# MoE stages rebuilt: gates broadcast by DMA, split down product three experts behind, three banks for the up product

### Which function is being tuned?

```python
x = x + 0.5 * ffn(ln(x))      # MoE: "moe0"
x = x + attention(ln(x))      # causal, 16 heads: "attn"
x = x + 0.5 * ffn(ln(x))      # the same MoE weights: "moe1"
x = x + 0.5 * tree_ffn(ln(x)) # "tree0"
x = x + mixture(ln(x))        # "mix"
x = x + 0.5 * tree_ffn(ln(x)) # "tree1"

def ffn(x):                   # 8 experts, 2 chosen for a token, 1 shared expert
    scores = softmax(x @ router_w)
    chosen = top_k(scores + expert_bias, 2)
    return swiglu(x, sw1, sw2, sw3) + sum(scores[e] * swiglu(x, w1[e], w2[e], w3[e]) for e in chosen)

def swiglu(x, w1, w2, w3):
    return (silu(x @ w1) * (x @ w3)) @ w2
```

### What was edited?

The gates, transposed to rows, are written to DRAM and read back by DMA, each row spread over all partitions, into the space of the tree weights; VectorE reads them there. The selection products and their constant are gone. The down product becomes three float32r products of a split weight and a split hidden value: ScalarE makes the high half of the hidden value (`hidden_high`), GpSimd the low one (`hidden_low`), and TensorE does the product three experts later. The up product goes round three banks, Silu output and hidden value round four buffers. The steps of the router and of the layer norm move to other experts. The weights of later phases are split in pieces, the high half on ScalarE, the low one on GpSimd, between the experts of `moe1`. The router's exponential stays an activation on ScalarE. The start of attention's preparation moves to later experts, and the load of the second half of its first slots waits for the last down product of `moe0`.

```diff
+LAG = 3
+        down_hi = sb("down_hi", [P, NX, P], F32R)
+        down_lo = sb("down_lo", [P, NX, P], F32R)
-        sel = sb("sel_s", [P, NE, P], F32R)
+        gates = [tin[:, e % 2, (e // 2) * L:(e // 2 + 1) * L].bitcast(F32) for e in range(NE)]
+        g_rows = nc.dram_tensor("g_rows", (2, NB, NE, L), F32, kind="Internal").ap()
+        UP_BANKS = 2, 3, psG
...
+            def gates_out(m, b):
+                n, sM = NB * m + b, S[f"moe{m}"]
+                sp.wait_ge(sM["gT"], b + 1)
+                sp.dma_start(g_rows[m, b], gT[0:NE, :]).then_inc(s_g, 16)
+                sp.wait_ge(s_g, 16 * (n + 1))
+                for k in range(NE // 2):
+                    if b:
+                        sp.wait_ge(sM["sg"], NE * (b - 1) + 2 * k + 2)
+                    elif m:
+                        sp.wait_ge(S["moe0"]["sg"], NE * NB)
+                    rows = g_rows[m, b, 2 * k:2 * k + 2].unsqueeze(0).to_broadcast([P, 2, L])
+                    sp.dma_start(tin[:, :, k * L:(k + 1) * L].bitcast(F32), rows).then_inc(s_G[k], 16)
...
+                if b == 0 and half:
+                    sp.wait_ge(S["moe0"]["down"], NX * NB)
...
+                    def hidden_low(b, i):            # GpSimd
+                        j = NX * b + i
+                        pool.wait_ge(s["h_hi"], j + 1)
+                        pool.wait_ge(s["down"], at_least(j - LAG + 1))
+                        nc.gpsimd.tensor_tensor(node_lo[j % LAG], h_s[:, j % 4, :], node_hi[j % LAG].bitcast(F32), ALU.subtract).then_inc(s["h_lo"], 1)
...
-                        pool.wait_ge(s_raw["tin"], 16)
-                        split_weights("tin", tin_hi[:], tin_lo[:], raw[:, 0:NCH * P].rearrange("p (a b) -> p a b", a=NCH))
-                        pool.wait_ge(s_tout, 16)
-                        split_weights("tout", tout_hi, tout_lo, tout)
-                        if p < n_phases - 1:
-                            rstd_of(NB * (p + 1))
-                        pool.wait_ge(s_raw["mixw"], 16)
-                        split_weights("mixw", mix_hi[:], mix_lo[:], raw[:, 0:10 * P].rearrange("p (a b) -> p a b", a=10))
...
+                    def hidden_high(b, i):           # ScalarE
+                        if i < 0:
+                            if b == 0:
+                                return
+                            b, i = b - 1, NX - 1
+                        j = NX * b + i
+                        act.wait_ge(s["h"], j + 1)
+                        act.wait_ge(s["down"], at_least(j - LAG + 1))
+                        copy(node_hi[j % LAG], h_s[:, j % 4, :]).then_inc(s["h_hi"], 1)
...
-                            act.wait_ge(s["h"], NX * b + max(i - 1, 0))
-                            nc.scalar.activation(act_s[:, i % 2, :], bank[:, i % 2, :], ACT.Silu).then_inc(s["silu"], 1)
+                            act.wait_ge(s["h"], at_least(j - 3))
+                            nc.scalar.activation(act_s[:, j % 4, :], bank[:, j % 2, :], ACT.Silu).then_inc(s["silu"], 1)
+                            hidden_high(b, i - 1)
...
-                                dve.wait_ge(s["bc_ps"], NE * b + i)
-                                V.tensor_tensor(a, a, bank[:, psG, :], ALU.mult).then_inc(s["sg"], 1)
+                                dve.wait_ge(s_G[(i - 1) // 2], 16 * (NB * (p // 2) + b + 1))
+                                V.tensor_tensor(a, a, gates[i - 1], ALU.mult).then_inc(s["sg"], 1)
                                 dve.wait_ge(s["sg"], NE * b + i)
                             dve.wait_ge(s["up_ps"], j + 1)
-                            V.tensor_tensor(h_s[:, i % 2, :], a, bank[:, 2 + i % 2, :], ALU.mult).then_inc(s["h"], 1)
+                            dve.wait_ge(s["h_lo"], at_least(j - 3))
+                            V.tensor_tensor(h_s[:, j % 4, :], a, bank[:, UP_BANKS[j % 3], :], ALU.mult).then_inc(s["h"], 1)
...
-                pe.wait_ge(sM["h"], NX * b + max(i - 1, 0))
-                three(bank[:, 2 + i % 2, :], up_hi[:, 2 * i + 1, :], up_lo[:, 2 * i + 1, :], b).then_inc(sM["up_ps"], 1)
+                pe.wait_ge(sM["h"], at_least(j - 2))
+                three(bank[:, UP_BANKS[j % 3], :], up_hi[:, 2 * i + 1, :], up_lo[:, 2 * i + 1, :], b).then_inc(sM["up_ps"], 1)
...
-                        mm(bank[:, psO, :], down[:, i, :], h_s[:, i % 2, :], start=(i == 0), stop=(i == NX - 1)).then_inc(s["down"], 1)
+                        mm(bank[:, psO, :], down_hi[:, i, :], node_hi[j % LAG], start=(i == 0), stop=False)
+                        mm(bank[:, psO, :], down_lo[:, i, :], node_hi[j % LAG], start=False, stop=False)
+                        pe.wait_ge(s["h_lo"], j + 1)
+                        mm(bank[:, psO, :], down_hi[:, i, :], node_lo[j % LAG], start=False, stop=(i == NX - 1)).then_inc(s["down"], 1)
...
                                 expert(s, b, i)
-                            if i:
-                                pe.wait_ge(s["gT"], b + 1)
-                                pe.wait_ge(s["sg"], NE * b + i - 1)
-                                mm(bank[:, psG, :], sel[:, i - 1, :], gT[:, bass.ds(b * L, L)], start=True, stop=True).then_inc(s["bc_ps"], 1)
-                                down_mm(b, i - 1)
+                            down_mm(NX * b + i - LAG)
```

More of the change, by code:

```diff
@@ L229, in macaron @@
         attT = yT
-        tout_hi, tout_lo = (QS[:, 4 * i:4 * i + 4, :].rearrange("p a (c d) -> p (a c) d", c=4) for i in range(2))
-        node_hi = [KS[:, i, :] for i in range(4)]
-        node_lo = [KS[:, 4 + i, :] for i in range(4)]
+        tout_hi, tout_lo = (t[:, 0:4, :].rearrange("p a (c d) -> p (a c) d", c=4) for t in (QS, KS))
+        node_hi, node_lo = ([t[:, 4 + i, :] for i in range(4)] for t in (KS, QS))
+        gates = [tin[:, e % 2, (e // 2) * L:(e // 2 + 1) * L].bitcast(F32) for e in range(NE)]
         vpad = v_aug[:].rearrange("p t h e -> p (t h e)")[:, 0:L + 2 * PADV]
@@ L248, in macaron @@
         s_down = sem("down_loaded")
+        s_g = sem("gates_in_dram")
+        s_G = [sem(f"gates_loaded_{k}") for k in range(NE // 2)]
         s_tout = sem("tout_loaded")
@@ L259, in macaron @@
         y_sb, y_ps = sem("y_in_sbuf"), sem("y_token_major")
-        w_hi = {k: sem(k + "_hi_ready") for k in ("up", "attw")}
-        w_ready = {k: sem(k + "_split") for k in ("up", "router", "sel", "attw", "tin", "mixw", "path", "tout")}
+        w_hi = {k: sem(k + "_hi_ready") for k in ("up", "attw", "down", "tin", "tout", "mixw")}
+        w_ready = {k: sem(k + "_split") for k in ("up", "router", "down", "attw", "tin", "mixw", "path", "tout")}
         setup_v, setup_p = sem("vector_setup"), sem("pool_setup")
@@ L312, in macaron, with weight_pieces @@
         A = PHASES.index("attn")
+        PIECES = {"tin": 4, "tout": 4, "mixw": 3, "down": 1}
+        def weight_pieces(name, k):
+            if name == "down":
+                return (*(t[:].rearrange("p a b -> p (a b)") for t in (down_hi, down_lo)), down_raw)
+            if name == "tin":
+                c = slice(k * L, (k + 1) * L)
+                return tin[:, 0, c], tin[:, 1, c], tin_raw[:, c]
+            if name == "tout":
+                return QS[:, k, :], KS[:, k, :], work[:, (16 + k) * L:(17 + k) * L]
+            c = slice(k * L, min((k + 1) * L, 10 * P))
+            return mix_w[:, c], mix_w[:, 10 * P + c.start:10 * P + c.stop], raw[:, c]
         def before_of(b):
@@ L430, in _, with body @@
                 s = S[ph]
[L431 to L434, removed]
-                    if p < n_phases - 1:
[L436 to L441, removed]
+                if ph.startswith("moe"):
+                    def hidden_low(b, i):
[3 more added lines that the diff above has]
+                        nc.gpsimd.tensor_tensor(node_lo[j % LAG], h_s[:, j % 4, :], node_hi[j % LAG].bitcast(F32), ALU.subtract).then_inc(s["h_lo"], 1)
+                    def body(b, last, renorm):
+                        first = b == 0
+                        for i in range(NX):
+                            if i == 6 and renorm:
+                                rstd_of(NB * (p + 1) + b - 1)
+                            if first and p == 0 and i == 2:
+                                rstd_of(2)
+                            if p == 0:
+                                if b == NB - 1 and i == 1:
+                                    rotated(0)
+                                if b == NB - 1 and i == 3:
+                                    rotated_low(0)
+                                if b == NB - 1 and i == 7:
+                                    rotated(1)
+                            elif last and i in (4, 6, 8):
+                                weights_low("tin", i // 2 - 2)
+                            elif b < 3 and i in (1, 4, 7) and 3 * b + i // 3 < 7:
+                                k = 3 * b + i // 3
+                                weights_low(*(("tout", k) if k < 4 else ("mixw", k - 4)))
+                            hidden_low(b, i)
+                    if p == 0:
+                        rstd_of(1)
```

(105 more changed lines are left out.)

152 lines of the change are left out of this document (62 added, 90 removed).

### What did one profiled run look like?

How to read it: one execution, slowest core, us unless ns; L and a number is a source line. 1 busy time by engine, 2 the same in 40 slices (tenths; PEclk the granted TensorE clock), 3 DMA queues, 4 the chain that set the end, 5 groups by cost and what they waited for, 6 DMA issues and landing times. The chain is left out here.

```text
span 713.8 us, 9498 instructions
## 1 busy us (share of the span) xinstructions
PE 620.3 (87%) x2998; PEld 425.8 (60%) x3014; DVE 514.0 (72%) x1127; ACT 376.0 (53%) x567; POOL 249.2 (35%) x191
## 2 busy tenths in 40 slices
PE   3899999998998968599999697989797876799997
PEld 2567667544544535466766575666476664577774
DVE  4878667678868783878775767777558886866774
ACT  2434432767757742334423575757453434387884
POOL 2100011003220000702000765857523333578886
PEclk9999999699969998899999999999899887899999
DMA  8100006464627002100000000000000000000000
GB/s 271 34 1 1 0 1 158 122 122 115 141 68 152 12 1 119 37 0 1 1 0 1 1 1 0 1 0 1 0 1 2 0 1 0 1 0 16 16 15 16
DMA packets 12657, 25.56 MB, mean 36 GB/s; under 512 B 2240, under 2 KB 6976, under 8 KB 11200
## 3 DMA queue, kind: packets, MB, share of 16 engines
q1 hardware_dynamic: 12608, 24.96, 13.6%
HBM read 17.61 MB, written 7.34 MB: 35 GB/s over the span
## 5 line engine op out<-in xcount | busy, mean ns | idle before, releaser
L484 POOL TENSOR_TENSOR KS<-work,KS 128x512 fp32r<-128x512 f32 x128 | 164.5, 1310 | 90.8 <-ACT KS L507 85.1
L1061 DVE SCALAR_TENSOR_TENSOR work<-bank,limit_s,work 128x512 f32<-128x512 f32 x128 | 90.3, 747 | 55.5 <-issue 47.6
L394 POOL TENSOR_TENSOR rstd<-veps,mhalf 128x4 f32<-128x4 f32 x24 | 25.9, 1079 | 286.3 <-DVE veps L750 285.8
L507 ACT ACTIVATE KS<-work 128x512 fp32r<-128x512 f32 x128 | 80.3, 627 | 36.3 <-DVE work L1061 36.3
L674 ACT ACTIVATE work<-bank,tb_s 128x512 f32<-128x512 f32 x128 | 87.3, 683 | 15.4 <-PE bank L1108 15.2
L624 ACT ACTIVATE work<-bank 128x1024 f32<-128x1024 f32 x64 | 78.1, 1246 | 28.2 <-PE bank L1283 17.3
L577 ACT ACTIVATE work<-bank 128x512 f32<-128x512 f32 x72 | 43.0, 598 | 86.0 <-PE bank L1108 84.4
L1196 PE MATMUL bank<-work,down_s 128*128 128x512 f32 x144 | 76.5, 613 | 4.7 <-DVE work L953 4.2
L1106 PE MATMUL bank<-xhi,up_hi 128*128 128x512 f32 x144 | 72.4, 503 | 0.0
L950 DVE TENSOR_TENSOR work<-work,bank 128x512 f32<-128x512 f32 x64 | 43.9, 686 | 29.5 <-PE bank L1213 25.7
L1106 PE MATMUL bank<-xhi,tin_s 128*128 128x512 f32 x128 | 64.1, 501 | 1.0 <-DVE dec L1054 1.0
(11 more groups left out here) (144 smaller groups left out, 1176.7 us busy)
## 6 DMA issues: line engine op xcount, KB each, us to landing
QS<-q_rows SPq DMA_DIRECT2D x16, 192.0 KB
KS<-k_rows SPq DMA_DIRECT2D x16, 192.0 KB
q_rows<-mix_w SPq DMA_DIRECT2D x8, 256.0 KB, 2.5
k_rows<-mix_w SPq DMA_DIRECT2D x8, 256.0 KB, 2.2
QS<-q_rows SPq DMA_DIRECT2D x16, 96.0 KB
KS<-k_rows SPq DMA_DIRECT2D x16, 96.0 KB
X<-in_x SPq DMA_DIRECT2D x4, 256.0 KB, 6.3
work<-in_tout SPq DMA_DIRECT2D x1, 1024.0 KB, 4.8
```

The source lines that it names most:

```text
L484: nc.gpsimd.tensor_tensor(node_lo[i % 4], h_s[:, i % 4, :], node_hi[i % 4].bitcast(F32), ALU.subtract).then_inc(s["h_lo"], 1)
L507: return nc.scalar.activation(dst, src, ACT.Copy, **kw)
L1061: V.scalar_tensor_tensor(h_s[:, (i + c) % 4, :], bank[:, 6 + t % 2, :], limit[:, c:c + 1], act_s[:, (i + c) % 4, :], ALU.is_lt, ALU.mult). ...
```

### How fast was the old version?

| what | us |
|---|---|
| median of three runs | 723.03 |
| lowest to highest | 717.69 to 736.31 |
| the profiled execution's own time | 715.61 |
| its span in the trace | 713.8 |
| TensorE busy | 620.3 (87%) |
| VectorE busy | 514.0 (72%) |
| ScalarE busy | 376.0 (53%) |
| GpSimd busy | 249.2 (35%) |

### What was expected?

The prediction took TensorE to bound both MoE phases. Its terms, 26 + 7 + 5 - 4 - 7 - 3 = 24 us less, led from 723 to about 699 us; likeliest 698 us, range 680 to 722.

### Did it help?

The edit cost 5.1% of the run time.

| | before | after |
|---|---|---|
| median, us | 721.49 (4 runs) | 755.53 (4 runs) |
| lowest to highest, us | 717.69 to 736.31 | 754.86 to 762.8 |
| span of the profiled execution, us | 713.8 | 753.1 |

The time rose: the ratio is 1.0513, 95% interval 1.042 to 1.0606. The forecast was 698 us with a range of 680 to 722. Some executions of a kernel run in a slower state with a lower granted clock: medians here are of all runs, while ratios and their intervals compare runs of the faster state alone, and differences between kernels are taken from the ratios. In the traces the first product of attention starts at 149.2 us (129.2 before) and the first product of `tree0` at 422.2 us (387.7 before). So of the 39.3 us by which the span grew, 20 lie in `moe0` and 14.5 in attention and `moe1`; 4.8 us lie behind it.

A forecast was written before the change was run, and what follows sets the result against it.

The forecast's parts named there:

- 4 us down for waits on ScalarE: MoE phases: ScalarE, with Silu, copies and weight pieces, comes near 2 us per expert, so 4 us of gain is lost.
- TensorE's 7.15 us wait in the first batch of `moe1`: First normalisation of `moe1`: GpSimd's weight splits delay the reciprocal deviation; splitting in pieces between experts should save 7 us.
- TensorE's saving: Both MoE phases: no selection products and shorter down products take about 26 us off TensorE.
- the 15 us forecast for the selection products: Both MoE phases: dropping 64 selection products of 0.23 us each, part of the 26 us off TensorE.
- The 5 us for waits spared by the three experts' distance: MoE phases: the down product three experts behind spares TensorE waits for the hidden value, perhaps 5 us.
- the 3 us for attention's slots: Start of attention: perhaps 3 us lost where it waits for its slots.
- Some 7 us: Start of `moe0`: first gates pass through DRAM while the input still loads, losing some 7 us.
- the mechanism named for a slower kernel: Eight batches: late gates hold in-order VectorE, 7 us or more each, about 56 us, giving about 740; chance of slower 0.11.

### Why was the prediction wrong?

**The main cause.** The time rose from 721.5 to 755.5 us (ratio 1.051) because of GpSimd's new subtraction of 128 x 512, one for each expert. Cutting it to 8 columns brought the ratio to 0.997; adding a subtraction whose result no product reads to the kernel without the split brought it from 0.996 to 1.047. Either way it is 36 to 39 us, the whole loss. The traces show two ways. The subtraction holds up VectorE operations whose operands all lie in SBUF: the router's multiplication that began inside it took 1.40 us in place of 0.42. And it stands ahead of the reciprocal deviation in GpSimd's order: that started 4.3 us after the variance in place of 0.08. Through both the router and the layer norm come late, and TensorE, which issues in order, stands before their transposes, 59.5 us in place of 21.0; behind such stands its clock was lower (0.87 in `moe0` in place of 1.00).

How much each way costs alone was not isolated. With the subtraction cut short the reciprocal deviation was still 2.2 to 3.8 us late, and the loss was gone; with the residual sum moved it was on time, the holds stayed, and the ratio was 1.022. So the late deviation alone does not make the loss, and the holds that were left without it made 2.2 of the 5.1 per cent.

**The step that failed: ScalarE and GpSimd were weighed by their occupancy.** The prediction took the new work of each engine (0.63 us of copy, 1.31 us of subtraction for an expert), found it below TensorE's period of about 2.3 us, put 4 us down for waits on ScalarE and nothing for GpSimd. The lengths were right (0.627 and 1.341 us). But GpSimd's time is not only its own: a multiplication of the router went from 425 to 1156 ns on the mean, and VectorE's wait for the reciprocal deviation from 4.1 to 16.8 us. A price of 4 us was really 36 to 39.

**The evidence was in the trace of before, and was read the wrong way.** The prediction put TensorE's 7.15 us wait in the first batch of `moe1` down to a reciprocal deviation that GpSimd computes too late. The timeline of before tells otherwise:

```profile
280.01 1.01 POOL L394 TENSOR_TENSOR rstd<-veps,mhalf 128x4 f32<-128x4 f32 x1 [18.93 <-DVE veps L750]
...
287.61 4.57 POOL L407 TENSOR_TENSOR tin_s<-work,tin_s 128x2048 fp32r<-128x2048 f32 x1
...
294.09 4.50 POOL L407 TENSOR_TENSOR QS<-work,QS 128x2048 fp32r<-128x2048 f32 x1
```

The deviation was ready at 281.02 us. VectorE's normalisation began at 289.52 us and took 9.41 us for four small operations that together take about 1.1 us at other places; it ended at 298.93 us, 0.34 us behind the last of GpSimd's splits. The instruction was under way and held. A change that gives GpSimd 72 more subtractions had to be judged by this row. This stand did go, as foretold, but for another reason than the one given, and the same hold came back in many small pieces.

The Trainium skill, in "SBUF — State Buffer", section "Who interferes with whom", says that VectorE and GpSimd share a pair of SBUF ports, that a VectorE operation with two inputs in SBUF contends with a GpSimd operation that reads SBUF, and that the loser blocks for the whole instruction. By that rule the multiplication that began inside GpSimd's subtraction must end behind it, and the trace agrees: it ended 0.28 us behind it. It also says that an operation with at most one SBUF input, outside the modes with two ports, does not contend; the up multiplication with one operand in a bank stayed at 687 ns before and after, also in the 31 cases where it began inside a subtraction. The normalisation reads one tile and two numbers for each partition, and was held all the same; whether it ran in such a mode no run shows. Nor does every GpSimd operation that reads SBUF hold VectorE for its whole recorded length: in the kernel with the float32 down product the same router multiplication began inside the 128 x 4 power of `rstd` (297.42 to 298.61 us) at 298.12 us and took 0.42 us. Here the measurement decides: it was the long subtractions and splits that held.

**TensorE's saving was sized rightly, but is not the end of the kernel.** The three split products take 0.69 us in place of 0.85, and the selection products are gone. But with the split undone and the rest of the change kept, the kernel took 719.2 us, ratio 0.996 (0.990 to 1.002) to before: the 15 us forecast for the selection products do not show. In that trace `moe1` is 7.7 us shorter than before, about what the stand of 7.15 us had cost it, and `moe0` is 2.3 us longer: VectorE waits 9.7 us there for gate transfers, and the granted clock is 0.96 in place of 1.00. Attention is 4.1 us longer, at 0.85 in place of 0.88. That these eat the gain is read from the trace; no run isolated it. The 5 us for waits spared by the three experts' distance and the 3 us for attention's slots were not measured by themselves.

**The start.** Some 7 us were forecast for the first gates to come through DRAM. VectorE waited 2.7 us for them in the changed kernel, so this was put too high. It waited another 4.3 us for the first gates of the second batch, and for none after that: the mechanism named for a slower kernel, gates that come late in each of eight batches, showed once.

**The order.** The change also put the residual sum and the layer-norm statistics, about 2.3 us on VectorE, ahead of the router's last part, and so the variance ahead of expert 5's hidden value. Moving them one expert later took the ratio from 1.051 to 1.022, about 21 us; the stand for the normalised rows halved (36.1 to 18.4 us), since the reciprocal deviation no longer stood behind a subtraction. With the subtraction cut short the same move brought nothing in the total (1.001 against 0.997), though the MoE phases of the two traces differ by 10.1 us in its favour, of one execution each. What the order is worth there stays open.

**What stays open.** With the subtraction cut short, or the residual sum moved, or both, attention took 157 to 158 us at a granted clock of 0.75 to 0.76, where it took 139 to 143 us at 0.88 to 0.90 in the kernels before and after; no run shows why. Behind the start of `tree0` the changed kernel is 4.8 us longer; with the subtraction cut short it is not (325.0 us, 326.1 before), and no run shows the link.

### What carries over to other kernels?

Before moving element-wise work to an idle GpSimd, look at what VectorE does in the same stretch: count its operations whose operands all lie in SBUF, and look in the trace for such operations that are several times longer than their twins and end just behind a GpSimd operation. A held instruction counts as busy and no wait names it, so compare mean lengths by shape with GpSimd quiet and busy. Look also at what stands behind the new work in GpSimd's own order: a small operation that another engine needs soon can come late by what the new work waits for. And where an engine issues in order, a delay in a side chain (router, layer norm) can make it stand where it waits for that chain, and run at a lower clock after it. To judge an edit of one phase, compare that phase as well as the total: here the clock of an unedited phase moved by enough to hide 10 us.

### What did the runs show of the hardware?

- GpSimd's 128 x 512 subtraction (1.3 us) lengthened VectorE's 128 x 256 multiplication from two SBUF operands from 0.42 to 1.40 us, until 0.28 us behind the subtraction's end. The VectorE multiplication of 128 x 512 with one operand in a bank stayed at 0.69 us, also in the 31 cases where it began inside a subtraction of the changed kernel.
- VectorE's normalisation of 128 x 128 (one tile, two numbers for each partition) was held too: four of them took 9.41 us behind two splits of 128 x 2048, in place of 1.11.
- GpSimd's 128 x 4 power, 1.19 us long in its record, did not hold the same multiplication that began inside it (0.42 us).
- A subtraction whose result no product reads cost the kernel 36 us by the ratios (0.996 to 1.047), as much as one in the middle of the chain of products.
- After a stand of 5.0 us TensorE's products came every 0.43 us in place of 0.23; the granted clock of `moe0` went from 1.00 to 0.87.
- The same attention phase took 138.9 us at a granted clock of 0.90 and 157.8 us at 0.75.
